# Six convolutions of a conv stack: shared products in convolutions 0, 2 and 4, and pairs handed over by DMA or by GpSimd

## The chip, the cores and the metric

The kernel runs on all 8 NeuronCores of one Trainium2 chip. Each core computes one of the 8 images and exchanges nothing with the others. The time is device microseconds of the slowest core.

## The reference

The input x is 8 images of 16 channels, 512 rows and 512 columns, float32. Three layers follow one another, each

```
out = relu(conv3x3(x, w1) + b1)
out = conv3x3(out, w2) + b2
x   = out + x
```

with "same" padding and 16 channels in and out: six convolutions in all, numbered 0 to 5 here. Convolutions 0, 2 and 4 end in a ReLU, 1, 3 and 5 in the addition of the residual. The last layer adds a bias to every element that depends on its row and column: nd = log(|c * rel| + 1) / (log(|c * pos| + 1) + eps) with rel = max(row - column, 0) and pos the row, but at least the threshold; h = relu(nd * W1 + b1), 32 wide; bias = h W2 + b2, one value for each channel.

## The kernel before

**Tiles.** Level L is the input of convolution L (level 0 is x, level 6 the output). A convolution goes down the image in 32 steps k. A step makes 128 partitions x 2 strips x 512 columns: two halves of 64 partitions, each with two pairs of rows of 16 channels, and two strips of the image. Each level is held twice, as `near` and `far`, rings of `NEAR[L]` and `FAR[L]` steps of [128, 2, 514]. Two of the four quadrants (32 partitions) of `far(L, k)` are overwritten with the same quadrants of `near(L, k + 1)`: this is a "pair" being handed on. TensorE then finds four adjacent rows in 64 partitions.

**TensorE.** A turn (c, k) of `conv` makes, for four output quadrants f and two halves h, three products, one for each column shift. Half of the quadrants read `near(c, k)`, half read `far(c, k)`. A product is 64 rows x 32 columns of weights by 512 columns in float32, which takes two passes of one tile; the eight tiles of the array work side by side. Convolution 5 first adds the position bias to its sums: `position` multiplies `hidden` by w2, one more product for each tile. The sums go to one of four pairs of PSUM banks (`SUMS = 4`).

**Levels.** ScalarE (`relu_level`) writes near (L339) and far (L344) of levels 1, 3 and 5 from PSUM. VectorE (`residual_level`) writes levels 2, 4 and the output from PSUM and the old level's far (L405) and copies near to far (L415). ScalarE also makes `hidden` for each step of convolution 5 (`hidden_rows`, L328), once the position products of the step before have read it. GpSimd does nothing but `hand_on`: two copies of 32 partitions x 1024 elements for each pair (L296).

**Order.** `JOBS`, the order of the 192 turns, comes from `order()`, which takes the turn that can start first by its own costs (1.0 for a turn, 1.33 in convolution 5, and a lag of 3.0 to the next convolution). Every engine goes through `JOBS` in this order. (c, k) needs (c - 1, k + 1). In the middle of the run the order goes round 5, 4, 3, 2, 1, with 0 in most rounds: `5.21 4.23 3.25 2.27 0.30 5.22 4.24 3.26 1.29 0.31`. SP's queue holds all other transfers: x (`load_near`, `load_far`), weights, the output, and `keep`, which saves parts of each level's step 0 for the last pair.

## Time and profile before

| | |
|---|---|
| median of 3 runs | 547.21 us (547.09 to 547.24) |
| profiled execution | 549.66 us |
| its span, slowest core (core 0) | 547.8 us; the others 544.6 to 547.0 |
| mean granted TensorE clock of the core | 0.995 |
| busy share: TensorE, GpSimd, ScalarE, VectorE | 98%, 67%, 51%, 32% |
| moved by DMA | 54.7 MB, 100 GB/s on average |

The span runs from the first to the last instruction of the slowest core. Times within it are counted from its start. PE is TensorE's matmul, PEld its weight load, DVE VectorE, ACT ScalarE, POOL GpSimd, SP SyncE. A matmul's duration holds the time until its results are written, so durations on one tile overlap; the distance of starts is what a pass costs.

### The profile page before, as it was taken

How to read it: one execution, taken by the hardware profiler on the slowest of the kernel's cores; microseconds unless marked ns; L12 is line 12 of the kernel's file. 1: busy time of each engine (PE TensorE's matmuls, PEld its weight loads, DVE VectorE, ACT ScalarE, POOL GpSimd, SP SyncE). 2: the span in 40 equal slices, each digit the busy share in tenths (PEclk: the TensorE clock that was granted, in tenths of full speed). 3: DMA queues.
4: the chain of work that ended last, by engine and by line, in shares of the span. 5: the costliest groups of instructions: out<-in, count | busy, mean ns of one | idle time of the engine just before them, and what ended most of it. 6: DMA issues, size and time to landing. Idle time of an engine off the chain costs nothing.

```text
span 547.8 us, 21242 instructions; the slowest of 8 cores (544.6 to 547.8 us)
## 1 busy us (share of the span) xinstructions
PE 537.3 (98%) x9792; PEld 354.2 (65%) x9792; DVE 172.9 (32%) x170; ACT 277.7 (51%) x324; POOL 364.8 (67%) x336
## 2 busy tenths in 40 slices
PE   7999999999999999999999999999999999999995
PEld 1344666677677776667777777777777677664441
DVE  0152433423233232232332322333323323342322
ACT  1534465454644646446444456445464564446562
POOL 0366778676668666766668666686666867687571
PEclk9989999999999999999999999999999999999999
DMA  8985332222332233322332223322233011101112
GB/s 225 288 257 149 99 98 80 80 87 93 119 113 98 79 117 118 116 80 80 118 117 79 79 79 117 118 79 79 85 114 116 2 41 41 77 5 41 79 41 116
DMA packets 24072, 54.73 MB, mean 100 GB/s; under 512 B 2064, under 2 KB 2832, under 8 KB 23984
## 3 DMA queue, kind: packets, MB, share of 16 engines
q1 hardware_dynamic: 23696, 53.18, 29.2%
q8 instruction: 77, 1.26, 1.0%
q10 hardware_dynamic: 288, 0.20, 0.2%
q14 instruction: 11, 0.09, 0.1%
HBM read 35.28 MB, written 16.78 MB: 95 GB/s over the span
## 4 chain that ended last, share of the span: by engine, by line
PE 94%; DMA 2%; ACT 1%; SPq 1%; POOL 0%; DVE 0%; issue 0%; ACTq 0%; POOLq 0%
PE ps L271 89%; PE ps L231 5%; DMA far<-x 2%; ACT hidden L328 1%; ACT near L339 0%; SPq L166 0%; POOL far L296 0%; SPq L169 0%; DVE out_tile L405 0%; ACT far L344 0%; ACTq L100 0%; POOLq L290 0%
## 5 line engine op out<-in xcount | busy, mean ns | idle before, releaser
L271 PE MATMUL ps<-far,w_sb 64*32 64x512 f32 x4608 | 496.8, 591 | 1.9 <-DMA far<-x 1.4
L271 PE MATMUL ps<-near,w_sb 64*32 64x512 f32 x4608 | 485.4, 591 | 1.2 <-DMA near<-x 1.2
L296 POOL COPY far<-near 32x1024 f32<-32x1024 f32 x310 | 353.7, 1141 | 170.6 <-ACT near L339 105.1
L271 PEld LDWEIGHTS ps<-near,w_sb 64*32 64x32 f32 x4608 | 204.9, 106 | 111.4 <-issue 55.5
L339 ACT ACTIVATE near<-ps,small_sb 128x1024 f32<-128x1024 f32 x96 | 106.9, 1114 | 245.9 <-PE ps L271 245.9
L271 PEld LDWEIGHTS ps<-far,w_sb 64*32 64x32 f32 x4608 | 180.1, 106 | 57.0 <-issue 26.9
L405 DVE SCALAR_TENSOR_TENSOR near<-ps,small_sb,far 128x1024 f32<-128x1024 f32 x64 | 82.2, 1284 | 237.4 <-PE ps L271 237.4
L344 ACT ACTIVATE far<-ps,small_sb 128x1024 f32<-128x1024 f32 x96 | 106.3, 1107 | 0.0
L328 ACT ACTIVATE hidden<-large_sb,small_sb 128x512 f32<-128x512 f32 (+40 forms) x128 | 74.1, 653 | 14.1 <-PE ps L231 14.1
L405 DVE SCALAR_TENSOR_TENSOR out_tile<-ps,final_bias,far 128x1024 f32<-128x1024 f32 x32 | 41.1, 1284 | 116.9 <-PE ps L271 116.9
L231 PE MATMUL ps<-hidden,large_sb 64*32 64x512 f32 x512 | 51.6, 589 | 1.2 <-ACT hidden L328 1.2
L415 DVE COPY far<-near 128x1024 f32<-128x1024 f32 x64 | 45.7, 714 | 8.1 <-DVE near L405 0.6
L231 PEld LDWEIGHTS ps<-hidden,large_sb 64*32 64x32 f32 x512 | 23.3, 106 | 14.7 <-issue 9.6
L296 POOL COPY far<-kept 32x1024 f32<-32x1024 f32 x10 | 10.3, 1034 | 0.5
L279 PE MATMUL ps<-zeros 64*32 64x512 f32 x64 | 5.7, 869 | 1.5 <-DVE zeros L417 1.5
L279 PEld LDWEIGHTS ps<-zeros 64*32 64x32 f32 x64 | 1.4, 148 | 4.9 <-issue 3.4
L419 DVE TENSOR_TENSOR final_bias<-small_sb 128x1 f32<-128x1 f32 x1 | 0.2, 160 | 7.0 <-DMA small_sb<-small 7.0
L350 ACT ACT_TABLE_LOAD x1 | 1.3, 1283 | 1.6 <-PEq L502 1.6
L368 DVE TENSOR_TENSOR magnitude<-small_sb 128x1 f32<-128x1 f32 x1 | 0.8, 810 | 1.2 <-DMA large_sb<-large 1.2
L382 DVE RECIPROCAL large_sb<-large_sb 128x128 f32<-128x128 f32 x1 | 1.0, 952 | 0.0
L314 ACT ACTIVATE large_sb<-large_sb 128x894 f32<-128x894 f32 x1 | 0.9, 950 | 0.0
L417 DVE MEMSET zeros<- 128x512 f32 x1 | 0.5, 485 | 0.9 <-PEq L502 0.9
(14 smaller groups left out, 3.8 us busy)
## 6 DMA issues: line engine op xcount, KB each, us to landing
near<-x SPq DMA_DIRECT2D x32, 512.0 KB, 5.1
far<-x SPq DMA_DIRECT2D x32, 512.0 KB, 4.5
out<-out_tile SPq DMA_DIRECT2D x32, 512.0 KB, 2.6
w_sb<-weights SPq DMA_DIRECT2D x5, 192.0 KB, 8.9
kept<-near SPq DMA_DIRECT2D x14, 64.2 KB, 2.5
large_sb<-large SPq DMA_DIRECT2D x1, 527.0 KB, 7.5
kept<-near SPq DMA_DIRECT2D x3, 128.5 KB, 4.2
w_sb<-weights ACTq DMA_DIRECT2D x1, 192.0 KB, 3.1
```

The source lines that it names most:

```text
L231: mm = pe.matmul(to[quad(f), h, :], w2[half(h), :], hidden[half(h), f, :], start=True, stop=False)
L271: mm = pe.matmul(to[quad(f), h, :], w, src[half(h), f // 2, shift:shift + COLS], start=(shift == 0 and L < CONVS), stop=(shift == 2))
L279: pe.matmul(ps[quad(f), 6 + h, :], zeros[half(h), 0:Q], zeros[half(h), :], start=True, stop=True)
L296: made = nc.gpsimd.tensor_copy(out=far(L, k)[q, :, 1:COLS + 1], in_=src[q, :, 1:COLS + 1])
L314: nc.scalar.activation(dist_sb, dist_sb, ACT.Ln, bias=1.0).then_inc(prep_a, 1)
L328: made = nc.scalar.activation(hidden[:, f, 0:width], dist_sb[:, at:at + width], ACT.Relu, bias=b1, scale=row_sb[:, which:which + 1])
L339: nc.scalar.activation(near(L, k)[:, :, 1:COLS + 1], sums(j), ACT.Relu, bias=bias_sb[:, c:c + 1]).then_inc(near_made[L], 1)
L344: nc.scalar.activation(far(L, k)[:, :, 1:COLS + 1], sums(j), ACT.Relu, bias=bias_sb[:, c:c + 1]).then_inc(far_made[L], 1)
L350: nc.scalar.activation(magnitude[:, 3:4], zeros[:, 0:1], ACT.Ln, bias=1.0)
L382: nc.vector.reciprocal(row_sb, row_sb).then_inc(prep_v, 1)
L405: nc.vector.scalar_tensor_tensor(out=to, in0=sums(j), scalar=bias, in1=far(L - 2, k)[:, :, 1:COLS + 1], op0=ALU.add, op1=ALU.add).then_inc ...
L415: nc.vector.tensor_copy(out=far(L, k)[:, :, 1:COLS + 1], in_=to).then_inc(far_made[L], 1)
```

## The change

**Shared products.** In convolutions 0, 2 and 4 (`SHARED`) the columns are split into even (E) and odd (O) ones. With weights a, b, c for the three shifts, an even output is b(E+O) + aO' + (c-b)O and an odd one b(E+O) + (a-b)E + cE'. The product b(E+O), of 256 columns, is made once in a PSUM tile of its own (`shared`); each output then takes two products of 256 columns. That is five products of half width where there were three of full width. What this adds:

- Levels 0, 2 and 4 are stored with the even columns first and the odd ones behind (`by_parity`); x and the output have this layout in memory too.
- Sums E+O of near and far: for level 0 both by GpSimd (`input_sums`), for levels 2 and 4 near by VectorE (in `residual_level`), far by GpSimd after the pair has arrived (`complete_sums`).
- Differences of weights by VectorE, once for each shared convolution (`weight_sums`).
- `shared` takes one pair of banks of PSUM, so three are left for sums (`SUMS = 3`). ScalarE reads it with the bias into `shared_sb` (`read_shared`), VectorE adds it to both halves of the sums and writes near (`add_shared`), ScalarE applies the ReLU in place and copies near to far. Before, ScalarE wrote both from PSUM.
- `residual_level` works strip by strip, with two operations instead of one.

**Pairs.** SP's queue holds `keep` and, in turns 25 to 167, the pairs, as two transfers of 32 partitions x 4112 bytes each. In the first 25 and the last 24 turns GpSimd copies them as before. `keep` writes to memory and no longer to SBUF. All other transfers move to ScalarE's queue (`transfers`), issued after a ReLU level. The output is written over `far` of level 4 and stored from there. far of x for steps 3 and 4 and the weights of convolution 2 are issued later than before: after turns of convolution 0.

**Order.** The lags are now 2.0, 3.0, 3.0, 3.5 and 2.5, a shared turn costs 0.83; the rings change as the diff shows. The middle of the order goes round `5.7 0.17 4.9 3.11 2.13 1.15`, the first 31 turns are `0.0 0.1 0.2 1.0 0.3 1.1 0.4 2.0 1.2 0.5 2.1 1.3 0.6 3.0 2.2 1.4 0.7 3.1 2.3 1.5 0.8 4.0 3.2 2.4 1.6 0.9 4.1 3.3 2.5 1.7 5.0`, and the last are `5.26 4.28 3.30 5.27 4.29 3.31 5.28 4.30 4.31 5.29 5.30 5.31`.

```diff
+PLANE = COLS // 2
 TILES = 4
+SHARED = (0, 2, 4)
 TURNED = (0, 0, 1, 1, 0, 0, 1)
-NEAR = (3, 3, 3, 2, 2, 3)
-FAR = (5, 3, 4, 2, 4, 3)
-SUMS = 4
-ORING = 2
-KEPT = (None, 0, 0, 1, 1, 2)
-LAG = 3.0
+NEAR = (3, 3, 2, 2, 2, 3)
+FAR = (5, 3, 4, 2, 5, 3)
+SUMS = 3
+PAIR_SUMS = 2
+NEAR_SUMS = {0: 3, 2: 2, 4: 2}
+LAG = (2.0, 3.0, 3.0, 3.5, 2.5)
...
+def by_pool(j, L):
+    return j < 25 or j >= 168
+SHARED_TURNS = {job: n for n, job in enumerate(job for job in JOBS if job[0] in SHARED)}
...
+            def hand_on(L, k):
+                sp.wait_ge(far_made[L], k + 1)
+                if k < STEPS - 1:
+                    sp.wait_ge(near_made[L], k + 2)
+                else:
+                    sp.wait_ge(kept_in[L], 48 if L % 2 else 64)
+                for i, q in enumerate((quad(TURNED[L]), quad(2 + TURNED[L]))):
+                    src = near(L, k + 1)[q, :, :] if k < STEPS - 1 else kept[L][i]
+                    sp.dma_start(far(L, k)[q, :, :], src).then_inc(next_in[L][k % FAR[L]], 16)
...
+            for j, (c, k) in enumerate(JOBS):
                 L = c + 1
-                if c == 0 and k + NEAR[0] < STEPS:
-                    sp.wait_ge(conv_done[0], k + 1)
-                    load_near(k + NEAR[0])
-                if c == 0 and k == 0:
-                    load_far(4)
-                elif c == 0 and k < 3:
-                    load_weights(k + 1)
-                elif c == 1 and k == 1:
-                    sp.dma_start(large_sb[:, :], large).then_inc(large_in, 16)
-                elif c == 1 and 2 <= k < 4:
-                    load_weights(k + 2)
                 if L < CONVS and k == 0:
                     keep(L)
-                if c == 1 and k + FAR[0] < STEPS:
-                    sp.wait_ge(conv_done[0], k + 1)
-                    sp.wait_ge(near_made[2], k + 1)
-                    load_far(k + FAR[0])
-                if L == CONVS:
-                    sp.wait_ge(near_made[L], k + 1)
-                    sp.dma_start(out[k], out_tile[:, k % ORING, :, :]).then_inc(out_stored[k % ORING], 16)
-            for i in range(ORING):
-                sp.wait_ge(out_stored[i], 16 * (STEPS // ORING))
+                if L < CONVS and k > 0 and not by_pool(j, L):
+                    hand_on(L, k - 1)
+                if L < CONVS and k == STEPS - 1:
+                    hand_on(L, k)
...
+            def wait_banks(j, c, k):
+                if j >= SUMS:
+                    before, at = JOBS[j - SUMS]
+                    if before in SHARED:
+                        pe.wait_ge(added[before], at + 1)
+                    else:
+                        pe.wait_ge(near_made[before + 1], at + 1)
+                        if before % 2 == 0:
+                            pe.wait_ge(far_made[before + 1], at + 1)
+                if c in SHARED and SHARED_TURNS[c, k] > 0:
+                    pe.wait_ge(shared_read, SHARED_TURNS[c, k])
+            def columns(c):
+                if c not in SHARED:
+                    return [(i, i, 0, COLS, i == 0, i == 2) for i in range(3)]
+                return [(0, PLANE, 0, PLANE, True, False), (3, PLANE + 1, 0, PLANE, False, True), None,
+                        (4, 0, PLANE, PLANE, True, False), (2, 1, PLANE, PLANE, False, True)]
...
+                for n, step in enumerate(columns(c)):
                     for t in range(2):
-                        if shift == 0 and t == 0:
-                            wait_near(c, k)
-                        if shift == 0 and t == 1:
-                            wait_far(c, k)
-                        src = far(c, k) if t else near(c, k)
+                        if n == 0:
+                            (wait_far if t else wait_near)(c, k)
+                        if step is None:
+                            pe.wait_ge(far_sums_made[c] if t else near_sums_made[c], k + 1)
+                            src = far_sums[c][:, k % PAIR_SUMS, :, :] if t else near_sums[c][:, k % NEAR_SUMS[c], :, :]
+                            i, first, at, count, start, stop = 1, 0, 0, PLANE, True, True
+                        else:
+                            src = far(c, k) if t else near(c, k)
+                            i, first, at, count, start, stop = step
                         for f in range(TILES):
                             if parity(L, f) != t:
                                 continue
                             for h in range(2):
-                                w = w_sb[half(h), c, t, 1 if seam(c, k, h, f) else 0, shift, :]
-                                mm = pe.matmul(to[quad(f), h, :], w, src[half(h), f // 2, shift:shift + COLS],
-                                               start=(shift == 0 and L < CONVS), stop=(shift == 2))
+                                end = 1 if seam(c, k, h, f) else 0
+                                tile = shared[quad(f), h, :] if step is None else to[quad(f), h, at:at + count]
+                                mm = pe.matmul(tile, w_sb[c][half(h), i, t, end, :],
+                                               src[half(h), f // 2, first:first + count],
+                                               start=start and L < CONVS, stop=stop)
+                    if step is None:
+                        mm.then_inc(shared_done, 1)
...
+            def pair_sums(L, src, to):
+                both = by_parity(L, src)
+                return nc.gpsimd.tensor_tensor(to, both[:, :, 0, :], both[:, :, 1, :], ALU.add)
+            def input_sums(k, quads_before):
+                if quads_before is not None:
+                    pool.wait_ge(*quads_before)
+                if k >= NEAR_SUMS[0]:
+                    pool.wait_ge(conv_done[0], k - NEAR_SUMS[0] + 1)
+                pool.wait_ge(x_near_in[k % NEAR[0]], 16 * (k // NEAR[0] + 1))
+                pair_sums(0, near(0, k), near_sums[0][:, k % NEAR_SUMS[0], :, :]).then_inc(near_sums_made[0], 1)
+                if k >= PAIR_SUMS:
+                    pool.wait_ge(conv_done[0], k - PAIR_SUMS + 1)
+                pool.wait_ge(x_far_in[k % FAR[0]], 16 * (k // FAR[0] + 1))
+                pair_sums(0, far(0, k), far_sums[0][:, k % PAIR_SUMS, :, :]).then_inc(far_sums_made[0], 1)
...
+            def complete_sums(L, k, quads_before):
+                if quads_before is not None:
+                    pool.wait_ge(*quads_before)
+                pool.wait_ge(*next_done(L, k))
+                if k >= PAIR_SUMS:
+                    pool.wait_ge(conv_done[L], k - PAIR_SUMS + 1)
+                pair_sums(L, far(L, k), far_sums[L][:, k % PAIR_SUMS, :, :]).then_inc(far_sums_made[L], 1)
...
+            quads_before = sums_before = None
+            if 0 in SHARED:
+                input_sums(0, None)
+            for j, (c, k) in enumerate(JOBS):
+                L = c + 1
+                if c == 0 and 0 in SHARED and k + 1 < STEPS:
+                    input_sums(k + 1, quads_before)
+                    sums_before = far_sums_made[0], k + 2
+                if L < CONVS and k > 0 and by_pool(j, L):
+                    hand_on(L, k - 1, sums_before)
+                    quads_before = next_done(L, k - 1)
+                if L in SHARED and k > 0:
+                    complete_sums(L, k - 1, quads_before)
+                    sums_before = far_sums_made[L], k
+                if L in SHARED and k == STEPS - 1:
+                    complete_sums(L, k, None)
+                    sums_before = far_sums_made[L], k + 1
...
+            def read_shared(c, k):
+                n = SHARED_TURNS[c, k]
+                act.wait_ge(shared_done, n + 1)
+                if n >= 2:
+                    before, at = list(SHARED_TURNS)[n - 2]
+                    act.wait_ge(added[before], at + 1)
+                nc.scalar.activation(shared_sb[:, n % 2, :, :], shared, ACT.Identity,
+                                     bias=bias_sb[:, c:c + 1]).then_inc(shared_read, 1)
...
+                    read_shared(c, k)
+                    act.wait_ge(added[c], k + 1)
+                    nc.scalar.activation(to, to, ACT.Relu).then_inc(near_made[L], 1)
+                    act.wait_ge(near_made[L], k + 1)
...
+                if c in SHARED:
+                    nc.scalar.activation(far(L, k)[:, :, 1:COLS + 1], to, ACT.Copy).then_inc(far_made[L], 1)
+                else:
+                    nc.scalar.activation(far(L, k)[:, :, 1:COLS + 1], sums(j), ACT.Relu,
+                                         bias=bias_sb[:, c:c + 1]).then_inc(far_made[L], 1)
...
+            def transfers(c, k):
+                if c == 0 and k + NEAR[0] < STEPS:
+                    act.wait_ge(conv_done[0], k + 1)
+                    if 0 in SHARED:
+                        act.wait_ge(near_sums_made[0], k + 1)
+                    load_near(k + NEAR[0])
+                if c == 0 and k + 3 < FAR[0]:
+                    load_far(k + 3)
+                if c == 0 and k < 2:
+                    load_weights(k + 2)
+                if c == 1 and k + FAR[0] < STEPS:
+                    act.wait_ge(conv_done[0], k + 1)
+                    act.wait_ge(near_made[2], k + 1)
+                    if 0 in SHARED:
+                        act.wait_ge(far_sums_made[0], k + 1)
+                    load_far(k + FAR[0])
+                if c == 1 and k == 1:
+                    act.dma_start(large_sb[:, :], large).then_inc(large_in, 16)
+                if c == 1 and 2 <= k < 4:
+                    load_weights(k + 2)
+                if c == 5:
+                    act.wait_ge(near_made[6], k + 1)
+                    act.dma_start(out[k], far(4, k)).then_inc(out_stored[k % FAR[4]], 16)
...
+                    for turn in JOBS[issued:j + 1]:
+                        transfers(*turn)
+                    issued = j + 1
...
+            def add_shared(j, c, k):
+                L = c + 1
+                dve.wait_ge(conv_done[c], k + 1)
+                if k >= NEAR[L]:
+                    dve.wait_ge(conv_done[L], k - NEAR[L] + 1)
+                if k == NEAR[L]:
+                    dve.wait_ge(kept_in[L], 48)
+                dve.wait_ge(shared_read, SHARED_TURNS[c, k] + 1)
+                both = shared_sb[:, SHARED_TURNS[c, k] % 2, :, :].unsqueeze(2).broadcast_to((P, 2, 2, PLANE))
+                nc.vector.tensor_tensor(by_parity(L, near(L, k)), sums_by_parity(j, c), both,
+                                        ALU.add).then_inc(added[c], 1)
...
+                for strip in range(2):
+                    part = nc.vector.scalar_tensor_tensor(
+                        out=to[:, strip, :, :], in0=sums_by_parity(j, c)[:, strip, :, :], scalar=bias,
+                        in1=old[:, strip, :, :], op0=ALU.add, op1=ALU.add)
+                part.then_inc(near_made[L], 1)
...
+                    if L in SHARED:
+                        if k >= NEAR_SUMS[L]:
+                            dve.wait_ge(conv_done[L], k - NEAR_SUMS[L] + 1)
+                        both = by_parity(L, near(L, k))
+                        nc.vector.tensor_tensor(near_sums[L][:, k % NEAR_SUMS[L], :, :], both[:, :, 0, :],
+                                                both[:, :, 1, :], ALU.add).then_inc(near_sums_made[L], 1)
```

## Rows read from the trace of the kernel before

**Rows 1.** The page: busy times, and the chain that ended last.

```profile
PE 537.3 (98%) x9792; PEld 354.2 (65%) x9792; DVE 172.9 (32%) x170; ACT 277.7 (51%) x324; POOL 364.8 (67%) x336
...
PE 94%; DMA 2%; ACT 1%; SPq 1%; POOL 0%; DVE 0%; issue 0%; ACTq 0%; POOLq 0%
```

**Rows 2.** Windows: busy us of each engine (instructions), granted clock, DMA share, GB/s.

```profile
0.00:97.20 97.20, 92.65 (x1580) 47.33 (x1588) 28.13 (x34) 45.58 (x48) 56.77 (x66) 0.97 0.58 169
97.20:480.00 382.80, 382.80 (x7143) 275.74 (x7134) 124.55 (x119) 198.56 (x234) 265.70 (x234) 1.00 0.26 90
480.00:543.20 63.20, 61.86 (x1089) 31.10 (x1074) 18.93 (x18) 33.51 (x42) 42.34 (x38) 1.00 0.13 52
543.20:547.80 4.60, 0.00 (x0) 0.00 (x0) 1.25 (x1) 0.00 (x0) 0.00 (x0) 1.00 0.28 114
```

**Rows 3.** Timeline of the first turn: start us, us, engine, line, tiles, count.

```profile
10.74 0.61 PE L271 MATMUL ps<-near,w_sb 64*32 64x512 f32 x4
12.45 0.61 PE L271 MATMUL ps<-near,w_sb 64*32 64x512 f32 x4
...
11.14 0.13 PEld L271 LDWEIGHTS ps<-far,w_sb 64*32 64x32 f32 x4 [0.27 <-issue]
11.17 0.12 PEld L271 LDWEIGHTS ps<-near,w_sb 64*32 64x32 f32 x4
...
13.19 1.11 ACT L339 ACTIVATE near<-ps,small_sb 128x1024 f32<-128x1024 f32 x1 [10.06 <-PE ps L271]
```

**Rows 4.** Timeline of the middle: ScalarE, VectorE, SP.

```profile
300.80 1.11 ACT L339 ACTIVATE near<-ps,small_sb 128x1024 f32<-128x1024 f32 x1 [3.10 <-PE ps L271]
301.81 1.11 ACT L344 ACTIVATE far<-ps,small_sb 128x1024 f32<-128x1024 f32 x1
304.17 2.27 ACT L328 ACTIVATE hidden<-large_sb,small_sb 128x188 f32<-128x188 f32 x4 [1.25 <-PE ps L231]
...
303.38 1.28 DVE L405 SCALAR_TENSOR_TENSOR near<-ps,small_sb,far 128x1024 f32<-128x1024 f32 x1 [3.11 <-PE ps L271]
304.79 0.70 DVE L415 COPY far<-near 128x1024 f32<-128x1024 f32 x1
306.81 1.28 DVE L405 SCALAR_TENSOR_TENSOR out_tile<-ps,final_bias,far 128x1024 f32<-128x1024 f32 x1 [1.32 <-PE ps L271]
...
308.12 0.34 SPq L221 DMA_DIRECT2D out<-out_tile  x1
```

**Rows 5.** Timeline of the middle: GpSimd, with and without a VectorE copy beside it.

```profile
304.79 2.67 POOL L296 COPY far<-near 32x1024 f32<-32x1024 f32 x2 [0.38 <-DVE near L405]
310.56 2.11 POOL L296 COPY far<-near 32x1024 f32<-32x1024 f32 x2 [3.10 <-ACT near L339]
```

**Rows 6.** Groups by form: busy us, mean ns of one, idle before.

```profile
L314 ACT ACTIVATE large_sb<-large_sb 128x894 f32<-128x894 f32 x1 | 0.9, 950 | 0.0
L328 ACT ACTIVATE hidden<-large_sb,small_sb 128x508 f32<-128x508 f32 x1 | 0.8, 803 | 0.0
L328 ACT ACTIVATE hidden<-large_sb,small_sb 128x188 f32<-128x188 f32 x1 | 0.5, 543 | 1.2 <-PE ps L231 1.2
...
L419 DVE TENSOR_TENSOR final_bias<-small_sb 128x1 f32<-128x1 f32 x1 | 0.2, 160 | 7.0 <-DMA small_sb<-small 7.0
```

**Rows 7.** DMA issues: timeline of SP; a quiet stretch; the page.

```profile
74.30 0.58 SPq L182 DMA_DIRECT2D kept<-near  x1
...
kept<-near SPq DMA_DIRECT2D x1, 128.5 KB, 2.5
...
kept<-near SPq DMA_DIRECT2D x3, 128.5 KB, 4.2
```

**Rows 8.** Timeline of VectorE at the end of the ramp.

```profile
95.67 1.16 DVE L415 COPY far<-near 128x1024 f32<-128x1024 f32 x1 [0.56 <-DVE near L405]
```

**Rows 9.** Timeline of the end: ScalarE and VectorE.

```profile
532.92 2.48 ACT L328 ACTIVATE hidden<-large_sb,small_sb 128x252 f32<-128x252 f32 x4
...
543.17 1.28 DVE L405 SCALAR_TENSOR_TENSOR out_tile<-ps,final_bias,far 128x1024 f32<-128x1024 f32 x1 [2.55 <-PE ps L271]
```

186 lines of the change are left out of this document (105 added, 81 removed).

## The prediction

> **What bounds the kernel now.** I read the busy shares and the chain that ended last first: TensorE is busy 98% of the span and makes 94% of the chain [rows 1]. The windows then split the span at the ends of the first and the last turn of convolution 5: a ramp of 97.2 us, a middle of 382.8 us in which TensorE is never idle, a tail of 63.2 us and 4.6 us for the last output [rows 2]. A turn "c.k" is step k of convolution c.
>
> The price of a turn is in the start-up, where its passes stand apart. The near tiles' passes at 10.74 and 12.45 are four passes apart: each of the eight 64x32 tiles starts a 512-column pass every 0.43 us, and the weights for the next are loaded inside it, in a burst of 0.13 us for four tiles [rows 3]. A turn is three shifts of two passes: 6 x 0.43 = 2.58 us. Two neighbouring turns' consumers show the same: ScalarE begins at 300.80 and VectorE at 303.38; the next, convolution 5 with two position passes more, at 306.81, so 3.43 us [rows 4]. ScalarE begins 0.31 us after the last pass has streamed (12.45 + 0.43 against 13.19) [rows 3].
>
> After the ramp come 161 turns, 31 of them of convolution 5: 161 x 2.58 + 31 x 0.86 = 442 us. The span shows 446.0 from 97.2 to 543.2, so 4 us of waits, all in the tail. GpSimd is second with 67%; ScalarE has 51% and VectorE 32% [rows 1]. That cover is what the change spends.
>
> **TensorE's work after.** A shared turn has five half-width products on each tile where three full-width ones stood: ten 256-column passes instead of six of 512. The granted clock is 1.0 in the middle [rows 2], its 2.4 GHz level, and 512 columns at two cycles take 0.4267 us; the other 3 ns are fixed. A short pass is 0.2133 + 0.003 = 0.217 us, the turn 2.17, the saving 0.41. Its 80 weight loads must come twice as fast: a burst for four tiles takes 0.13 us of a 0.217 us pass and the other four tiles' burst runs beside it [rows 3], so they fit. Bounds: 0.213 us a pass, and 0.24 if each load left 25 ns uncovered. I take 0.217, as the fixed part is a measured row.
>
> The rows show 3 ns fixed for a pass. The Trainium skill (TensorEngine Tiling (Array Packing), Instruction Overhead) gives each matmul about 60 cycles of overhead, which speaks against halving them; at 25 ns a pass a shared turn would be 2.38 us and save 0.2, half as much. Its own result is the third rival.
>
> The written-out order puts 18 shared turns in the first 31, then 83 plain and 78 shared: 83 x 2.58 + 78 x 2.17 + 31 x 0.86 = 410 us instead of 442.
>
> **The ramp.** In turns 0 to 24 GpSimd still makes the pairs: 20 of them, two copies each, 2.11 us a pair [rows 5]. It also gets 28 sums of 512 outputs. The trace has none. The nearest row is the copy of 1024 elements, 1.03 to 1.06 us (half of 2.11), which reads as much; bounds are half of it (512 elements) and twice it, 0.53 and 2.1. I take 1.1. From the first pair, at 17.5 us in the old order, 20 x 2.1 + 24 x 1.1 = 68 us run to 86; the last sum gates 2.5, and 2.5, 1.7 and 5.0 follow: 2.17 + 2.58 + 3.44 + 0.3 = 8.5. That is 94.5. GpSimd works in program order, so it also waits for results that are themselves late: a shared level reaches it after an addition and a ReLU, 2.4 us after the product instead of 1.15, some 2 us over the first rounds. A copy of VectorE that starts while GpSimd copies stretches the pair from 2.11 to 2.67 [rows 5], 2 us more over some four meetings. 98.5 us: the 7 us that TensorE saves here are lost to GpSimd. Bounds: 88 with GpSimd never late (10.25 + 18 x 2.17 + 12 x 2.58 + 3.44 + 4 for the x loads), 122 with sums of 2.1.
>
> The Trainium skill (GPSIMD Engine Reference, 3.1 Elementwise — side-by-side cycle accounting) has 4497 ns for a sum of 2048 fp32 elements; a quarter is 1.12 us, and the ramp would be 99 by it.
>
> **The middle.** A round is 5, 0, 4, 3, 2, 1. On TensorE: 3 x 2.58 + 0.86 + 3 x 2.17 = 15.1 us; before, six turns cost 16.3. I follow one round from the end of 1, to see what gets late.
> - 5 ends at 3.44, 0 at 5.61. Its shared product is there 4 passes (0.87) earlier, at 4.74. ScalarE reads 512 elements per partition: 1.11 less 512 x 0.83 ns (the slope between 188 and 508 columns, 543 to 803 ns) = 0.68 [rows 4, 6]: done at 5.44. There is one shared buffer, so 4 waits for this read; it could have started at 5.61 - 0.31 = 5.30, so 0.2 is lost. 4 ends at 7.98.
> - The addition of 0 (VectorE, PSUM and SBUF in, like the 1.28 us row) runs 5.63 to 6.91. ReLU now reads SBUF. Nearest rows: 950 ns for 894 elements, so 1.06 for 1024; by the hidden rows 803 + 516 x 0.83 = 1.23 [rows 6]. I take 1.08, to 8.03, as neither has a scale tile. Starts are 1.01 apart for 1.11 long [rows 4], so the copy holds ScalarE until 9.15, 0.13 of handshake included (304.66 to 304.79 [rows 4]). Behind it read of 4 to 9.83, addition to 11.15, ReLU to 12.27.
> - Then the pair, by DMA. SP's queue takes pairs in the order of the turns, so a pair waits behind the one of the turn before; in this round each predecessor's level is ready first. The second transfer is issued 0.6 after the first; 128.5 KB lands 2.5 us after its issue in a quiet stretch, 4.2 in the median [rows 7]. So 3.1 to 4.8; I take 3.5, as the queue holds nothing else. The far half is there at 15.8. The next 5 needs it 0.86 after its start (position passes first), which is 0.56 after the end of 1.
>
> This loop asks for 15.8 - 0.56 = 15.2 us, TensorE for 15.1 + 0.2 = 15.3: TensorE stays ahead by a hair. ScalarE's own chain is three times (0.68 + 0.04 + 1.28 + 0.04 + 1.08 + 0.13 + 0.98 = 4.23) + 2.1 of hidden rows (2.27 less the overlap of the next start) = 14.8. VectorE: six strips of 512 at 0.72 (half of 1.28 - 0.16, plus the 0.16 of a one-element operation [rows 6]), three additions of 1.28, two copies of 0.70, two near sums of 0.72, 11.0 us; between additions 4 and 2 it has 3.0 us of work against 3.1 of ScalarE's. GpSimd has four sums. With 0.15 for meetings and late landings I put the round at 15.45. Hidden by this reckoning: ScalarE's three DMA issues, 0.34 us each like the output's, under its copy [rows 4] (uncovered: 1.0 a round); the near sums; x loads issued 2.6 us later, which have a round to land.
>
> 22 rounds of 15.45 against 15.1: 8 us of waits.
>
> The rows have VectorE's copy at 95.67 taking 1.16 instead of 0.70 beside GpSimd [rows 5, 8]. The Trainium skill (SBUF — State Buffer, SBUF: two separate sides) says that the pair of ports shared by them is an exclusive lock, taken also by a VectorE operation with two SBUF inputs, as the new near sums are. By my timeline GpSimd's four sums fall elsewhere; if each met one, a round would be up to 1 us longer.
>
> **The tail.** With one turn between 4.k and 5.(k-1), the level is ready 2.42 + 2.13 = 4.55 us after 4 ends, but wanted at 2.58 - 0.2 + 0.86 = 3.25: 1.3 twice. ScalarE's part (2 x 4.23 + 2.4 = 10.9 against 10.4) adds 0.9 in two rounds; back-to-back 4.30 and 4.31 add 0.2. The end is a chain through ScalarE: before, the last hidden rows but one start at 532.92 and the last turn ends at 543.17 [rows 9]. Counted from the end of 4.30, its level's copy and then 4.31's (each 4.23 of ScalarE) now finish at +7.6, these hidden rows (2.48) at +10.0, 5.30 to +13.8, 5.31 to +17.3, where TensorE alone needs 2.2 + 3 x 3.44 = 12.5: 4.8. Together 8.5 us. The output ends 4.9 after it.
>
> **Sum.** 98.5 + 410 + 8 + 8.5 + 4.9 = 530 us of span against 547.8: 18 less. The profiled execution took 549.66 us for its span, the median of the runs is 547.21; I take the difference over: 529.
>
> **Rivals.**
> 1. Only TensorE counts (17%): pairs land in 3.1 us and sums cost 0.53, so the ramp is 88 to 92, no wait but the 0.2: 511 to 521. For it: the middle was without a gap. Against: GpSimd works in order.
> 2. The loop of 0, 4, pair, 5 decides (14%), on the other side. If pairs land as in the median row, 4.8 instead of 3.5, a round is 16.5: 22 x 1.05 = 23 us more, 552. It decides from a round of 16.3, 0.9 us above mine. For it: loads and outputs share the DMA engines. Uncovered DMA issues on ScalarE give 16.2, 546.
> 3. Short passes cost 0.24 (6%): 96 x 0.21 = 20, part of it in waits anyway: 540 to 545. Against: 3 ns in rows 3.
> 4. Dear sums (8%): at 1.6 us the ramp is 110, 541; from 1.9 it is no gain.
>
> The forecast (522 to 537) has 50%, something between it and 545 another 5%. The range 514 to 545 leaves 2 in 10 out. Under 0.2% a measurement of this kernel tells nothing: faster 86%, same 3%, slower 11%.
>
> **What the changed profile would show.** Convolution passes of 256 columns 0.217 us apart; windows with a ramp near 98, then rounds of 15.4 us between outputs, against 16.3; TensorE idle for 3 to 5%, most of it released by the pair's DMA at 5 and by ScalarE's read at 4; GpSimd near 90% busy up to 85 us and below 35% later; ScalarE near 80%. I am wrong if outputs are more than 16 us apart, if GpSimd's sum is far from 1.1 us, or if the tail's waits pass 15 us.

## The result, and the profile after

The changed kernel takes 633.05 us (median of 4 runs, 631.36 to 635.02) against 547.15 us beside it: 1.157 times as long, 95% interval [1.154, 1.160]. The forecast was 529 us and faster; it is slower by 86 us. In some executions, of the kernel before too, some cores have a lower granted clock and take some per cent longer: times and ratios of the experiments leave these executions out (of the best version four of six, 560 to 565 us), and where only one or none was left, single cores at the full clock are compared.

The profiled execution is the one of 631.36 us. Its cores differ, as those of the kernel before did not (the view by cores: span, granted clock):

```profile
core 3: 629.6 us, clock 0.924
core 4: 602.9 us, clock 0.990
```

The windows, split as [rows 2] at the ends of the first and last turns of convolution 5 (5.0 and 5.31), with 5.22 between them, before which every round has its six turns. The columns are the stretch, its us, busy us of TensorE, of its weight loads, of VectorE, ScalarE and GpSimd (with instructions), granted clock, DMA share and GB/s. Core 3, the slowest, and under it the granted clock of its worst stretch:

```profile
0.00:120.70 120.70, 102.31 (x2158) 53.87 (x2163) 71.73 (x82) 57.20 (x66) 81.59 (x85) 0.89 0.48 148
120.70:529.10 408.40, 385.88 (x8808) 206.11 (x8803) 234.40 (x286) 229.27 (x285) 94.28 (x86) 0.93 0.57 153
529.10:624.40 95.30, 87.83 (x1920) 45.90 (x1904) 58.02 (x62) 53.06 (x70) 50.05 (x44) 0.96 0.23 77
...
84.00:246.00 162.00, 160.22 (x3344) 81.66 (x3336) 89.95 (x108) 88.88 (x110) 55.74 (x51) 0.81 0.50 134
```

Core 4, whose clock was 1.00 in the middle,

```profile
0.00:115.20 115.20, 95.59 (x2158) 48.88 (x2163) 73.74 (x82) 56.85 (x66) 82.86 (x85) 0.97 0.51 152
115.20:504.30 389.10, 362.14 (x8808) 197.86 (x8806) 235.35 (x286) 229.07 (x286) 94.46 (x86) 1.00 0.59 161
504.30:598.10 93.80, 87.30 (x1920) 47.72 (x1903) 57.40 (x63) 52.84 (x70) 49.83 (x44) 0.98 0.24 78
598.10:602.90 4.80, 0.00 (x0) 0.00 (x0) 1.40 (x2) 0.00 (x0) 0.00 (x0) 0.77 0.29 117
```

and the middle of the same core in the kernel before:

```profile
93.70:448.10 354.40, 354.40 (x6600) 190.72 (x6595) 113.36 (x108) 184.58 (x217) 247.84 (x217) 1.00 0.28 93
```

Core 4 is the one to read for mechanisms, as the clock hides nothing there. Where the same core of the kernel before had 93.7, 354.4, 92.1 and 4.4 us, it has 115.2, 389.1, 93.8 and 4.8: 58 us, of which 21 are in the ramp and 35 in the middle. It is also the fastest core. The other 27 us are the slowest core's own, and they are not the clock's alone: core 3 stood at 0.81 for 162 us, but core 7, at 0.99 in its middle, needs 404.6 us for it and 621.5 for the whole. On core 3 a round took 19.6 us while the clock was at 0.81 and 18.7 in the twelve rounds behind it.

The durations themselves came out as forecast. The timeline of TensorE has shared passes 0.21 to 0.22 us apart (core 3):

```profile
304.70 0.42 PE L315 MATMUL ps<-near,w 64*32 64x256 f32 x4
...
304.92 0.42 PE L315 MATMUL ps<-near,w 64*32 64x256 f32 x4
...
305.13 0.42 PE L315 MATMUL ps<-near,w 64*32 64x256 f32 x4
```

and the groups by line (busy, mean ns, idle before) show the addition, ReLU and GpSimd's sum where they were put: 1.28, 1.08 and 1.1 us.

```profile
L336 POOL TENSOR_TENSOR far_sums<-far 128x512 f32<-128x512 f32 x96 | 108.4, 1130 | 340.1 <-issue 321.2
L554 DVE TENSOR_TENSOR near<-ps,shared_sb 128x1024 f32<-128x1024 f32 x96 | 123.0, 1281 | 145.3 <-ACT shared_sb L425 105.3
L435 ACT ACTIVATE near<-near 128x1024 f32<-128x1024 f32 x96 | 101.6, 1059 | 161.9 <-DVE near L554 161.9
```

So the engines' work was priced right and the waits between them were not. ScalarE's timeline of a middle round (core 4) shows the first of these waits. Between the copy of level 1 and the read of convolution 4's shared sums lie three DMA issues:

```profile
282.53 1.06 ACT L448 ACTIVATE far<-near 128x1024 f32<-128x1024 f32 x1
282.61 0.34 ACTq L483 DMA_DIRECT2D far<-x  x1
283.00 0.44 ACTq L477 DMA_DIRECT2D out<-far  x1
283.54 2.36 ACTq L480 DMA_DIRECT2D near<-x  x1
286.00 0.69 ACT L425 ACTIVATE shared_sb<-ps,small_sb 128x512 f32<-128x512 f32 x1 [2.41 <-issue]
```

The first two run under the copy, as forecast; the third holds the queue for 2.36 us, and the read starts 2.41 us after the copy has ended. This is the longest of them. Over the middle the first issue takes 0.34 us each time, the second 0.82 on average (median 0.45, longest 1.84), the third 0.58 (median 0.39). On average the read starts 0.97 us late, and the addition behind it waits too (VectorE starts it at 286.82, after 5.4 us of idle time).

The second wait is the pair's. The DMA view of core 4's middle (queues with their share of the 16 engines; issues with KB and median us to landing), against [rows 7]:

```profile
q10 hardware_dynamic: 8784, 32.11, 27.0%
q8 instruction: 69, 1.13, 1.3%
...
far<-near SPq DMA_DIRECT2D x221, 128.5 KB, 3.3
out<-far ACTq DMA_DIRECT2D x22, 514.0 KB, 6.8
far<-x ACTq DMA_DIRECT2D x20, 514.0 KB, 4.5
near<-x ACTq DMA_DIRECT2D x19, 514.0 KB, 8.6
```

Taken level by level from the semaphores, the pair of level 5, which decides, is whole 5.05 us after its level (0.08 to the first issue, 0.56 to the second, 4.41 to the landing), where 3.5 was forecast; that of level 3 needs 3.65, that of level 1, right behind the transfers of x, 6.9. On average a turn of 5 takes 5.05 us instead of 3.43, so TensorE waits 1.6 us a round there; a turn of 2 takes 2.75 instead of 2.19, one of 4 2.41 instead of 2.16. 389.1 us for 22 rounds are 17.7 us each: the forecast loop of 15.2 plus 1.55 for the pair and 1.0 for the read make 17.75.

The trace also shows what the rounds would be without that traffic. The last load of x is issued at 461.8 us; the two rounds of the middle that begin after it, with pairs and outputs as before, take 15.35 us each, which is the forecast's round, and TensorE is busy throughout. Cores 3 and 7 have the same 15.3 to 15.4 us there.

```profile
473.60:504.30 30.70, 30.63 (x808) 18.16 (x806) 21.74 (x26) 20.04 (x26) 6.12 (x6) 1.00 0.50 126
```

### The profile page after: what moved, and what is told of

Same layout as the page of the kernel before. It is cut to its first block and busy times, and to the rows that moved or that the text cites. A ratio compares the mean times of both kernels' runs of the same rounds, so it can differ in the third digit from the quotient of the medians.

```text
span 629.6 us, 28285 instructions; the slowest of 8 cores (602.9 to 629.6 us)
## 1 busy us (share of the span) xinstructions
PE 576.0 (91%) x12864; PEld 305.9 (49%) x12864; DVE 365.6 (58%) x432; ACT 339.5 (54%) x420; POOL 225.9 (36%) x214
## 5 line engine op out<-in xcount | busy, mean ns | idle before, releaser
L315 PE MATMUL ps<-near,w 64*32 64x512 f32 (+1 forms) x5376 | 499.5, 499 | 13.8 <-issue 8.7
L315 PE MATMUL ps<-far,w 64*32 64x512 f32 (+1 forms) x5376 | 486.3, 502 | 25.8 <-POOL far L359 12.2
L315 PEld LDWEIGHTS ps<-near,w 64*32 64x32 f32 x5376 | 195.5, 112 | 142.7 <-issue 113.0
L315 PEld LDWEIGHTS ps<-far,w 64*32 64x32 f32 x5376 | 179.1, 110 | 135.1 <-issue 77.5
L336 POOL TENSOR_TENSOR far_sums<-far 128x512 f32<-128x512 f32 x96 | 108.4, 1130 | 340.1 <-issue 321.2
L554 DVE TENSOR_TENSOR near<-ps,shared_sb 128x1024 f32<-128x1024 f32 x96 | 123.0, 1281 | 145.3 <-ACT shared_sb L425 105.3
L435 ACT ACTIVATE near<-near 128x1024 f32<-128x1024 f32 x96 | 101.6, 1059 | 161.9 <-DVE near L554 161.9
L578 DVE SCALAR_TENSOR_TENSOR near<-ps,small_sb,far 128x512 f32<-128x512 f32 x128 | 89.9, 746 | 27.6 <-PE ps L315 27.3
L448 ACT ACTIVATE far<-near 128x1024 f32<-128x1024 f32 x96 | 101.7, 1059 | 3.0
L359 POOL COPY far<-near 32x1028 f32<-32x1028 f32 x72 | 84.2, 1169 | 39.4 <-ACT near L435 30.4
## 6 DMA issues: line engine op xcount, KB each, us to landing
far<-near SPq DMA_DIRECT2D x238, 128.5 KB, 3.6
far<-kept SPq DMA_DIRECT2D x10, 128.5 KB, 2.5
```

Of the source, the lines that this page charges most:

```text
L315: mm = pe.matmul(tile, w_sb[c][half(h), i, t, end, :], src[half(h), f // 2, first:first + count], start=start and L < CONVS, stop=stop)
L336: return nc.gpsimd.tensor_tensor(to, both[:, :, 0, :], both[:, :, 1, :], ALU.add)
L359: nc.gpsimd.tensor_copy(out=far(L, k)[q, :, :], in_=near(L, k + 1)[q, :, :]).then_inc(next_in[L][k % FAR[L]], 16)
L435: nc.scalar.activation(to, to, ACT.Relu).then_inc(near_made[L], 1)
L448: nc.scalar.activation(far(L, k)[:, :, 1:COLS + 1], to, ACT.Copy).then_inc(far_made[L], 1)
L554: nc.vector.tensor_tensor(by_parity(L, near(L, k)), sums_by_parity(j, c), both, ALU.add).then_inc(added[c], 1)
```

## The experiments

Eighteen kernels ran. Below, "middle" is the time from the end of 5.0 to that of 5.22 on core 4 unless another is named; a "stall" is a gap of over 0.5 us between the starts of two matmuls in it, counted in the trace. The kernel before has none, the change 29 on core 4 (37 us beyond the usual spacing): 13 end 0.04 us after the pair of level 5 has landed, 11 end 0.09 us after ScalarE's read of the shared sums, and 5 end at nothing that TensorE waits for. The cores of one execution differ by up to 16 us in the middle, so a table at the end of this section has all eight. Matmuls are counted as the program has them, 40 in a shared turn, 24 in a plain one, 32 in one of convolution 5; the profile shows each as two.

**Sharing or the pairs' way.** `SHARED = (0, 2, 4)` becomes `()`.

> The changed kernel with SHARED empty: plain products everywhere, no sums, no shared read, no addition; pairs by DMA in their own queue in turns 25 to 167, transfers on ScalarE's queue, three sum buffers and the new rings stay. Theory A (a round of the changed kernel is set by the loop 0, addition, ReLU, 4, addition, ReLU, pair by DMA, 5, which needs the shared products to be so long): without them the level of 4 is there 1.1 us after its product, the pair has three turns to land, and a round costs what TensorE needs, 16.3 us: 545 to 560 us. Theory B (the moved transfers and the pairs by DMA are what costs, by themselves or by the granted clock): most of the loss stays, above 590 us.

563.99 us, ratio 1.029 [1.025, 1.034], middle 366.5 us. That is just above theory A's range and far from B's. So 17 us of the loss come from the rest of the change, and sharing itself costs another 69 where it was to save 30.

**All pairs by GpSimd.**

```diff
-    return j < 25 or j >= 168
+    return True
```

> The changed kernel with all pairs by GpSimd, as in the first 25 and last 24 turns. Theory A: the pair of level 5 no longer waits behind loads and outputs in the DMA engines (2.2 us instead of 5), but GpSimd then has five pairs of 2.13 and four sums of 1.1 in a round, 15.1 us, and more where it meets VectorE on the ports: rounds of 16.5 to 17.5, GpSimd above 90% busy, 585 to 610 us. Rival (only ScalarE's DMA issues ahead of the read of 4 cost, 1.0 us a round, the pairs' way doesn't matter): 615 to 635.

610.5 us, ratio 1.116 [1.109, 1.123], at the upper edge of theory A. Faster than the change, though GpSimd is 91% busy in the middle: the pair at 5 stalls only 0.4 to 0.6 us, but 4 waits 0.8 to 1.1. DMA pairs as they are cost more than a full GpSimd.

**Three transfers apart, still in ScalarE's queue.** The output and the near x go behind the copy of 4, the far x behind that of 2.

```diff
                         for turn in JOBS[issued:j + 1]:
-                            transfers(*turn)
+                            if turn[0] != 1 or c != 4 or j < 21 or j >= 168:
+                                transfers(*turn)
+                            else:
+                                put_off.append(turn)
```

> The changed kernel with ScalarE's transfers put off in the middle: none behind the ReLU of 0; output and near load of x behind the copy of 4; far load of x behind the copy of 2. Theory A: the read of 4 follows its copy at once (now 1.0 us later on the mean), and the pair of level 5 competes with one transfer less: rounds 1.0 to 1.8 us shorter, 595 to 612 us. Rival (the pair's landing alone sets the loop, and as loads now start nearer to it, it lands later): no gain, 625 to 640.

657.1 us, more than either theory had. The read is on time (0.09 us before the copy ends) but the pair of level 5, now right behind two transfers of 514 KB, lands 6.9 us after its level, and a round takes 19.3 us. What stands just ahead of the deciding pair is worth more than ScalarE's issues.

**Little x, little output.** 16 of 128 partitions are moved.

```diff
-                act.dma_start(near(0, k), x[k, 0])
+                act.dma_start(near(0, k)[0:16], x[k, 0][0:16])
...
-                    act.dma_start(out[k], far(4, k))
+                    act.dma_start(out[k][0:16], far(4, k)[0:16])
```

> The changed kernel, but the loads of x from step 5 on and all outputs move 16 of 128 partitions only, so the result is wrong from there on; the number of transfers stays. Theory A: pairs find the DMA engines free and land 3.1 to 3.6 us after their level instead of 5.05, and no issue on ScalarE is held up: rounds of 15.3 to 15.8, 565 to 580 us, the ramp almost unchanged. Theory B (shared products, additions or the granted clock cost by themselves): rounds stay above 17, over 605 us.

The kernel leaves out the other 112 partitions of x from step 5 on and of every output. The cores at the full clock take 558 to 570 us instead of the change's 603 to 622. On core 0 the pair of level 5 lands in 3.3 us, the wait at 5 falls to 0.2, a round to 16.0. The theory's 15.3 to 15.8 was missed: the read stays 0.74 us late, and of core 0's 15 stalls 14 end with it.

**Transfers in SyncE's queue, grouped behind level 2's pair.**

```diff
-                act.dma_start(near(0, k), x[k, 0])
+                sp.dma_start(near(0, k), x[k, 0])
...
+                if by_pool(j, L) or c == 1:
+                    for turn in JOBS[issued:j + 1]:
+                        transfers(*turn)
```

> The loads of x, the weights and the stores of the output leave ScalarE's queue for SyncE's. In turns 25 to 167 the three of a round are issued together, right behind the two issues of level 2's pair. Theory (middle part): two things stretch the loop of the round, ScalarE's three issues between its copy of level 1 and its read of convolution 4's shared sums (0.97 us on core 4), and the pair of level 5, which is in flight beside those transfers (5.05 us after its level instead of 3.5). Both go: the read then starts about 0.05 us before or behind the copy's end, the pair of level 5 lands in about 3.2 us (as where x and the output were cut to 16 partitions), TensorE waits under 0.3 us at convolution 5, and a round takes 15.3 to 15.6 us (core 4 before: 17.9). 22 rounds by 2.4 us are 53: about 575 to 585 us. The pair of level 2 or 4 should land later instead (6 us or more), and cost nothing as long as it has slack. Rival: transfers only move the harm to another pair, so that a round stays at 17 us or more with the wait at convolution 2 or 4, and the time stays above 605.

587.39 us (core 4: 580.7 against 602.9). Both waits are gone: the read starts 0.09 us before the copy ends, TensorE waits 0.15 us at 5. The middle falls from 389.1 to 366.3. Yet a round takes 16.7 us, not 15.3 to 15.6: something else takes over 1 us a round.

**And the copy of level 1 behind the read of 4.**

```diff
                 if c in SHARED:
                     read_shared(c, k)
+                    while late_copies:
...
+                if c in SHARED and c == 0 and j + 1 < len(JOBS) and JOBS[j + 1][0] in SHARED:
+                    late_copies.append((L, k))
+                    return
```

> As the kernel with the transfers in SyncE's queue, and ScalarE writes level 1's copy behind its read of convolution 4's shared sums instead of ahead of it. Theory: the copy (1.06 us) leaves the loop of 0, 4, the pair and 5; if that loop still decides, a round loses up to 1.06 us, down to TensorE's own 15.1 to 15.3. Where the kernel with the transfers in SyncE's queue is already at 15.3 to 15.6 us, this one is at 15.2 to 15.4 and the whole is 1 to 5 us shorter. Rival: ScalarE's chain of the three shared turns (14.8 us forecast) or the levels' later copies decide, and nothing is gained or up to 5 us lost, with ScalarE's reads starting late.

582.59 us, middle 363.8. Little, as forecast; the loop no longer decides.

The trace shows what does. TensorE stands still mostly inside turns of 2 and 3, and mostly at the same places of the program in this kernel and in the one above. A turn of 3 waits for its operands only at its start; the stall below is 2.6 us behind that. Timeline of core 4:

```profile
270.97 0.64 PE L357 MATMUL ps<-near,w 64*32 64x512 f32 x4
...
272.56 0.10 PEld L357 LDWEIGHTS ps<-far,w 64*32 64x32 f32 x1 [1.83 <-issue]
272.56 0.61 PE L357 MATMUL ps<-far,w 64*32 64x512 f32 x1 [0.93 <-issue]
```

No releaser, only "issue": the engine had nothing to run. The DMA view of 269.9 to 271.1 us has the queues full, and in them one packet of instructions:

```profile
q1 hardware_dynamic: 119, 0.43, 89.7%
q8 instruction: 1, 0.02, 4.6%
```

That packet (16 KB) is in at 270.93, 1.63 us before TensorE goes on. Of the 16 stalls of this core's middle (16 us in all) 15 end 1.2 to 1.7 us after such a packet; the other ends with ScalarE's read. One packet comes in 5.3 us, so chance would put one or two of 16 there. That the packets are TensorE's follows from their number: 69 in this middle and 52 in that of the kernel before, where TensorE has 17624 and 13195 records, so 255 and 254 for each. Of the change's own 29 stalls on core 4 only the 5 that end at no wait are of this kind (7 us); on the eight cores 5 to 8. With the other two waits gone, there are 9 to 15. TensorE's instructions come late through DMA engines that are full of data.

**The ramp's pairs by DMA too, then all of them.** `return j >= 168` on the kernel with the transfers in SyncE's queue; `return False` on the one with the late copy.

> As the kernel with the transfers in SyncE's queue, with the pairs of the first 25 turns by DMA too; in the last 24 they stay with GpSimd. It asks where the start's 17 to 22 us too many come from. Theory A (GpSimd in program order, 20 pair copies of 1.1 us behind sums, and VectorE's operations of two tensors in SBUF slowed from 0.69 to 1.5 us while GpSimd works): the first turn of convolution 5 ends 5 to 12 us earlier than with GpSimd's pairs (115 us on core 4 as changed). Theory B (the start is a chain of levels, and a pair by DMA of 4 us in place of GpSimd's 2.1 to 2.6 lengthens each link): it ends 5 to 10 us later. Middle and end as in the kernel with the transfers in SyncE's queue.

> As the kernel with the late copy of level 1, with every pair by DMA, in the last 24 turns too. It asks whether GpSimd's pairs are worth anything at the end, where TensorE waits for levels. If a pair by DMA lands in 3.3 us against GpSimd's 2.1 plus its place in the queue, the last 24 turns take 5 to 10 us more (98.6 us as changed from the 22nd turn of convolution 5 on core 4); if GpSimd's order and the slowed VectorE cost as much, they take the same within 3 us. The start follows the kernel with the ramp's pairs by DMA.

Ramps of 121.6 and 119.7 us on core 4 instead of 115.2 and 112.9: theory B holds in sign and size, so the ramp is a chain of levels, and a pair of GpSimd is the shorter link. With 613.1 us (ratio 1.122) and 613.8 neither is a way out; the tail stays within 3 us.

**Sharing in turns 25 to 167 alone.** In the others, six passes of 256 columns from the same parity planes, on the kernel with the late copy.

```diff
+def shares(c, k):
+    return c in SHARED and 25 <= JOBS.index((c, k)) < 168
...
+                if c in SHARED and not shares(c, k):
+                    return [(0, PLANE, 0, PLANE, True, False), (1, 0, 0, PLANE, False, False), (2, PLANE + 1, 0, PLANE, False, True),
+                            (0, 0, PLANE, PLANE, True, False), (1, PLANE + 1, PLANE, PLANE, False, False), (2, 1, PLANE, PLANE, False, True)]
```

> As the kernel with the transfers in SyncE's queue and the late copy, but convolutions 0, 2 and 4 share products only in turns 25 to 167; in the others they make six passes of 256 columns a strip from the same parity planes (2.6 us instead of 2.17), ScalarE writes both copies of their level from the sums, no pair sums are made, and GpSimd has its pairs alone. Theory: the start is long (113 to 116 us to the first end of convolution 5, against 97.2 before the change) because a shared turn's addition, read, ReLU and copy are links of the chain, VectorE's operations of two tensors in SBUF take 1.5 instead of 0.69 us beside GpSimd, and GpSimd does 24 sums between its pairs. Without these it ends at 95 to 100 us, the last part stays at 92 to 95, the middle at 16.5 us a round: 560 to 570 us. Rival: the start is long for another reason, the second half of TensorE's instructions or the levels' parity layout, and then it stays over 108 us and the whole over 575.

572.2 us, ratio 1.047 [1.041, 1.053]. The ramp is 106.9 us instead of 112.9 (eight cores: 102 to 108 instead of 112 to 116), the tail 86.2 instead of 91.9: 12 us from turns in which TensorE does more. The middle is the same on average (364 and 363 us). Less than the theory had for the ramp (95 to 100). Its windows:

```profile
0.00:106.90 106.90, 93.15 (x2396) 61.90 (x2401) 44.49 (x60) 50.77 (x49) 54.91 (x61) 0.97 0.57 158
106.90:468.00 361.10, 350.20 (x8816) 216.48 (x8808) 241.92 (x286) 230.66 (x289) 93.15 (x86) 1.00 0.67 174
468.00:554.20 86.20, 84.93 (x2080) 53.44 (x2062) 32.05 (x45) 50.16 (x59) 37.18 (x33) 1.00 0.28 90
```

**No shared products, transfers in SyncE's queue.**

> No shared products at all, pairs as in the change, the loads and stores in SyncE's queue. With them in ScalarE's queue this took 564 us, 17 above the kernel before, with 0.4 us of waits at convolution 5 and a start of 100 to 103 us. Theory: pairs that land late behind the loads cost some of it, so the middle falls from 16.7 to about 16.35 us a round (TensorE's own 2.58 x 5 + 3.43) and the whole to 550 to 557 us. Rival: nothing in it hangs on the queue, and it stays at 560 to 566.

558.1 us, ratio 1.020 [1.017, 1.023], 6 less than with ScalarE's queue, just above the theory's range. The DMA engines are as busy as in the kernel with the late copy (0.67 and 0.66), and there is one stall on this core. Full engines alone don't starve TensorE: a turn has 24 matmuls here. The middle (361.3) gained 5 of the 7 us that the theory had.

**The three transfers apart, in SyncE's queue**: the output behind the pair of level 1, near x behind that of level 3, far x behind that of level 2.

> As the kernel with the late copy and the transfers in SyncE's queue (16.5 us a round, middle 364 us on core 4), but the three transfers of a round are issued apart: the store of the output behind the pair of level 1 (turn of 0), the load of near x behind that of level 3 (turn of 2), that of far x behind that of level 2 (turn of 1). In that kernel 16 of 16 stalls of TensorE's matmuls over 0.5 us in the middle end 1.2 to 1.7 us after a 16 KB packet of instructions has arrived, at the same places of the program in two kernels, with every operand ready. Theory: TensorE's instructions come late because the 16 DMA engines are busy without a break for 6 to 8 us behind the three transfers of 514 KB. Apart, the gaps shrink or fall to under 8 in number, and a round takes 15.5 to 16.2 us (the middle 341 to 357). Rival: the load as such, not its grouping, delays them, or the store now delays the pair of level 5; then the middle stays at 360 or rises.

573.6 us, ratio 1.050 [1.046, 1.055]; 11 stalls instead of 16, the middle 357.8 instead of 363.8 on core 4, just outside the theory's range, and 354 instead of 363 on average of the eight cores, inside it. All 11 stalls end 1.2 to 1.5 us after an instruction packet.

**Little x and output there.** 16 of 128 partitions, as above, on the kernel with the late copy.

> As the kernel with the late copy and the transfers in SyncE's queue, with 16 of 128 partitions of x from step 5 on and of the outputs moved. Takes the data away from beside TensorE's instructions and leaves all else. Theory (instructions late behind the data): the stalls over 0.5 us in the middle fall from 16 to under 5 and a round takes 15.2 to 15.6 us (middle 334 to 343, against 364). Rival (the gaps are TensorE's own, by the number of instructions per microsecond, whatever the DMA engines do): the gaps stay at 12 or more and a round over 16.2 us.

553.1 us, ratio 1.011 [1.008, 1.013]. No stall on any core, a middle of 337.7 us (337 to 338 on all eight), 15.35 a round:

```profile
112.20:449.90 337.70, 337.29 (x8816) 203.40 (x8808) 246.84 (x287) 227.97 (x288) 95.06 (x86) 1.00 0.47 103
```

TensorE has the same 8816 matmuls as in the kernel with the late copy. This is the forecast's round of 15.45 us; what stood between was data. The pair of level 5 is not what changed: it landed 3.6 us after its level in both.

**TensorE's wait for the bank of the shared sums just ahead of the shared step**, on spread transfers and plain ends.

```diff
-                if shares(c, k) and SHARED_TURNS[c, k] > 0:      # at the start of the turn
-                    pe.wait_ge(shared_read, SHARED_TURNS[c, k])
+                        if step is None and t == 0 and SHARED_TURNS[c, k] > 0:
+                            pe.wait_ge(shared_read, SHARED_TURNS[c, k])
```

> Shared products in turns 25 to 167 alone, the three transfers of a round spread in SyncE's queue, ScalarE's copy of level 1 behind the read of convolution 4, and TensorE's wait for the bank of the shared sums moved from the start of a turn to just ahead of its shared step (two direct steps, 0.43 us, later). Theory: the 0.3 to 0.5 us that convolution 4 loses each round behind ScalarE's read of 0's shared sums go (22 rounds: 7 to 11 us), the spread gives the 6 us of middle that it gave before, the plain start 5 to 7 us: middle 345 to 352 us, the whole 555 to 562 us. Rival: the wait only moves, TensorE's queue fills behind it later in the turn, and the whole is 562 to 570.

555.9 us, ratio 1.015 [1.012, 1.018], middle 350.3 us, where the spread kernel had 357.8. Inside the theory's ranges. The usual turn of 4 takes 2.16 us instead of 2.41, which is 5.5 us over the middle; on average of the eight cores the middle gains less, 352 instead of 354.

**Pairs of levels 1 and 3 by GpSimd as well.**

```diff
-    return j < 25 or j >= 168
+    return j < 25 or j >= 168 or L in (1, 3)
```

> As the kernel with the later bank wait, with the pairs of levels 1 and 3 by GpSimd throughout; those of 2, 4 and 5 stay with DMA in the middle. Takes 0.51 MB a round from the DMA engines (of 2.8) and adds about 4.5 us of copies to GpSimd's 6.6 us of sums. Theory (traffic delays TensorE's instructions): stalls over 0.5 us fall from 11 or 12 to under 8, and the middle is 3 to 8 us shorter. Rival: GpSimd's copies slow VectorE's operations of two tensors in SBUF and come late in its program order; the middle is longer by 3 us or more.

0.988 [0.985, 0.991] of the kernel before: 539.55 to 541.83 us. 3 to 6 stalls on the eight cores instead of 10 to 14; core 4's middle is 337.4 us, the average of the eight 339 instead of 352, a larger gain than forecast:

```profile
105.60:443.00 337.40, 335.99 (x8811) 252.42 (x8805) 257.00 (x286) 229.81 (x291) 197.15 (x175) 1.00 0.55 152
```

**Traffic added to the kernel before.**

```diff
+                if 25 <= JOBS.index((c, k)) < 168:
+                    sp.dma_start(extra[JOBS.index((c, k))], x[k, 0][0:48]).then_inc(extra_moved, 16)
```

> The kernel before, with a transfer of 192 KB a turn from x to memory that nothing reads added in turns 25 to 167 (1.2 MB a round, as much as the change adds with its pairs and wider rows). Nothing waits for it but the queue and the end. Theory A (traffic alone makes TensorE's instructions late): where the kernel before has no stall of TensorE over 0.5 us in the middle, 5 or more appear, each 1 to 2 us behind a packet of instructions, and it takes 5 to 20 us more. Theory B (only with the shorter matmuls, which use up instructions 1.6 times as fast): no such stalls, and within 3 us of before, unless loads of x come late.

Ratio 1.005 [1.003, 1.008], 3 us more, one stall (0 to 2 on the eight cores). Theory B holds: a DMA share of 0.58 instead of 0.28 does nearly nothing to a kernel with 24 matmuls a turn:

```profile
94.60:449.50 354.90, 354.03 (x6596) 250.51 (x6589) 113.39 (x108) 184.45 (x217) 247.39 (x217) 1.00 0.58 166
```

**Sharing in 2 and 4 alone.** `return c in (2, 4) and ...` on the kernel with the later bank wait.

> As the kernel with the later bank wait, with shared products in convolutions 2 and 4 alone; convolution 0 makes six passes of 256 columns (48 matmuls instead of 40, 2.6 us instead of 2.17), and GpSimd and VectorE lose its sums and its addition. TensorE's own round is 0.43 us longer (15.5). Theory: most of what sharing in 0 gives is kept, since TensorE decides; a round is 0.2 to 0.5 us longer, the whole 4 to 10 us longer than there. Rival: with the loop of 0, 4, pair and 5 shorter by a read and an addition (and TensorE's waits at 4 gone) it is the same or up to 5 us faster.

565.1 us, ratio 1.033 [1.030, 1.035], 9 us more than with sharing in all three, inside the theory's range. Core 4 alone misleads here: its middle is 18 us longer (368.1), but the average of the eight is 362 against 352, and TensorE's own work grew by 9.5. The stalls are about as many (8 to 16 against 10 to 14).

**Two edits alone on the change**: transfers in SyncE's queue, grouped, and pairs of 1 and 3 by GpSimd.

> The changed kernel with two edits: loads and stores in SyncE's queue (grouped behind level 2's pair), and the pairs of levels 1 and 3 by GpSimd in the middle too. Theory: TensorE's instructions are less often late (fewer than 9 stalls over 0.5 us in the middle, against 14 to 16 with all pairs by DMA) and the middle of core 4 falls from 366 us to 350 to 358; start (115) and end as there; the whole 572 to 580 us. Rival: GpSimd's copies are late in its order, as in the kernel with all pairs by GpSimd (611 us), and the middle stays at 366 or over.

588.0 us, ratio 1.073 [1.065, 1.080], middle 367.1 us with 21 stalls. The theory missed and so did my reading of traffic: the share of the DMA engines is 0.54, as in the version of 541 us, but the transfers are grouped. Its rival named the right middle, but not the reason: TensorE waits 0.03 us at 5, and the time is in the stalls. With the transfers grouped, two pairs fewer took 2 us off the middle (364 against 366 on average of the eight cores); apart, 13. The two pairs of kernels differ in the late copy, the plain ends and the bank wait too, so that the grouping makes this difference is argued, not shown. Shown is that the mean share of the engines doesn't decide: with all pairs by GpSimd and the transfers grouped in ScalarE's queue it is 0.31, and still 5 to 7 stalls on a core end behind an instruction packet. What lies just ahead of the packet may.

**A third pair by GpSimd**, `L in (1, 2, 3)`.

> As the kernel with the pairs of levels 1 and 3 by GpSimd (541 us; GpSimd 58% busy in the middle, DMA engines 55%, a round 15.4 us on core 4), with that of level 2 by GpSimd too. Theory: TensorE is at its own 15.1 to 15.3 already within 0.3 us, so at most 3 us are left to gain: 538 to 542 us. Rival: GpSimd now has 13 us of a 15.4 us round in program order, level 2's sums come late at convolution 2 and VectorE is slowed: 545 to 565 us.

0.985 [0.983, 0.988] of the kernel before, 539.0 us; middle 337.7 us, GpSimd 73% busy. The best version, 8 us below the kernel before. The first theory held.

**All eight cores.** The middle on the cores at the full clock, the DMA share of the core read, and the stalls of a core that end 1.15 to 1.75 us after an instruction packet and at no wait for the pair of level 5 or for the shared read:

| kernel | middle, us | average | DMA share | such stalls |
|---|---|---|---|---|
| before | 354 | 354 | 0.28 | 0 |
| before, traffic added | 354 to 355 | 354 | 0.58 | 0 to 2 |
| change | 389 to 405 | 395 | 0.59 | 5 to 8 |
| no sharing | 360 to 367 | 365 | 0.64 | 0 |
| no sharing, SyncE's queue | 359 to 361 | 360 | 0.67 | 0 to 1 |
| all pairs by GpSimd | 376 to 382 | 380 | 0.31 | 5 to 7 |
| little x and output | 349 to 353 | 351 | 0.44 | 0 |
| transfers in SyncE's queue, grouped | 363 to 371 | 366 | 0.66 | 10 to 16 |
| the same, pairs of 1 and 3 by GpSimd | 356 to 372 | 364 | 0.54 | 11 to 14 |
| grouped, late copy | 360 to 371 | 363 | 0.66 | 9 to 15 |
| and little x and output | 337 to 338 | 338 | 0.47 | 0 |
| late copy, transfers apart | 349 to 358 | 354 | 0.68 | 6 to 13 |
| and plain ends, later bank wait | 349 to 356 | 352 | 0.69 | 9 to 13 |
| and pairs of 1 and 3 by GpSimd | 337 to 344 | 339 | 0.55 | 3 to 5 |
| and that of 2 | 335 to 339 | 338 | 0.47 | 0 to 3 |

## Why the prediction was wrong

Right: what TensorE does in a shared turn (2.17 us), and with it 15.1 us a round; the durations of addition, ReLU and sums; the round of 15.45 us itself, once data is away (15.35), in the change's own last rounds too. The third rival, a short pass of 0.24 us, falls with them. The Trainium skill (TensorEngine Tiling (Array Packing), Instruction Overhead) has about 60 cycles for each matmul; with eight tiles at work the passes stand 0.21 to 0.22 us apart, and no such cost shows in them.

Against its own terms, core 4 took 17 us more in the ramp (115.2 for 98.5), 49 in the middle (17.7 us a round for 15.45) and 8 in the tail, and the slowest core another 27.

Wrong:

1. "So 3.1 to 4.8; I take 3.5, as the queue holds nothing else." A queue of its own shares the 16 DMA engines, and the round moves 2.8 MB instead of 1.5. 5.05 us on core 4, so past the end of the range, and 34 us over the 22 rounds. This is rival 2, with its condition met and more, so dearer than the 552 that I gave it; it also held the dearer pair and the uncovered issues on ScalarE as alternatives, and both came.
2. "ScalarE's three DMA issues, 0.34 us each like the output's, under its copy." The three take 1.75 us on average, not 1.02: one of the last two is at times held for up to 2.4 us. The read comes 0.97 us a round late, 21 us. Moving the transfers to SyncE's queue ended both waits and took 23 us from the middle, not 55, because stalls for instructions grew from 5 to 8 on a core to 10 to 16.
3. Not in the sum at all: the instructions. I counted weight loads against the pass and found that they fit; that 200 matmuls come in 15.1 us instead of 152 in 16.3 was not set against what brings them. On average of the eight cores the middle of 363 us became 354 with the transfers apart, 352 with the later bank wait and 339 with two pairs fewer by DMA; with x and the output cut it became 338 at once. Traffic decides this as a whole; how much of it acts through late instructions and how much otherwise is not shown, as the counted stalls are 16 of some 26 us.
4. "There is one shared buffer, so 4 waits for this read [...] 0.2 is lost." It is 0.25 us in the usual turn of 4, because the wait stood at the start of the turn, and in the change the turn of 2 waits for the late read of 4 in the same way, 0.56 us.
5. The ramp, 98.5 forecast and 115 to 121 measured. GpSimd is busy for 82.9 us on core 4, where 20 pairs of 2.1, 28 sums of 1.1 and 2 us for meetings make 75; it also stood idle for levels that came late, and VectorE was not on my path. In the ramp its near sums take 1.40 us and its copies 0.98, in the middle 0.77 and 0.71 (groups of core 4, ramp, then middle):

```profile
L597 DVE TENSOR_TENSOR near_sums<-near 128x512 f32<-128x512 f32 x12 | 16.8, 1396 | 0.0
L591 DVE COPY far<-near 128x1026 f32<-128x1026 f32 x12 | 11.8, 980 | 0.8
...
L597 DVE TENSOR_TENSOR near_sums<-near 128x512 f32<-128x512 f32 x44 | 33.7, 767 | 0.0
L591 DVE COPY far<-near 128x1026 f32<-128x1026 f32 x44 | 31.2, 710 | 5.7
```

   GpSimd is 72% busy in the one and 24% in the other. That is the meeting which I wrote "falls elsewhere"; in the middle it did, in the ramp it did not. VectorE's addition, which reads PSUM and one tensor in SBUF, takes 1.27 us in the ramp and 1.30 in the middle. The Trainium skill (SBUF — State Buffer, SBUF: two separate sides) has an exclusive lock on ports that GpSimd shares with VectorE's operations of two SBUF inputs; the trace agrees, as those grow and the addition does not. That the lock makes the ramp long was only argued; measured is that turns without shared products take 6 us off it on core 4, and that 7.5 us more (101.2 against 93.7) remain with no sharing at all. Those stay open: the three banks' sets instead of four, the loads' order and the new keeping of rows were not tried apart.
6. The tail's waits were 8.5 us by forecast. From 5.22 to 5.31 TensorE has 77.6 us of work by the forecast's prices and took 93.8, so the waits are 16. With plain turns it took 86.2: sharing there costs 7.6 us and saves nothing.
7. The slowest core: the sum went by one core with the clock at 1.0. Core 3 had 0.81 for 162 us, and is 27 us behind core 4; but core 7 is 19 us behind it with the full clock nearly throughout, and has 42 stalls where core 4 has 29. So the clock's part is a minor one, about 1 us a round while it lasted, and the rest is waits that differ from core to core. In each of the change's four executions at least two cores had a mean of 0.94 or less, in the profiled one of the kernel before none was under 0.99. What lowered it was not tried.

The signs that I named spoke clearly. Two that were to prove me wrong came: rounds of 17.7 us (more than 16) and 16 us of waits in the tail (more than 15); the third, GpSimd's sum, was right at 1.13. TensorE was idle for 9%. ScalarE was busy for 59% in the middle where I had near 80%, but that figure was a slip: its chain of 14.8 us counts VectorE's three additions, in which ScalarE waits.

## What to carry to other kernels

When a change shortens an engine's work, put the same factor on what feeds it: the rate at which its instructions come, the transfers just ahead of the one that gates, the queue in which a critical instruction stands behind DMA issues. When the cores of a chip run the same program, read all of them before a difference of a few us is believed: two of the comparisons here came out otherwise on one core than on eight. Price a transfer from a stretch with the traffic that will be there, not from a quiet one; and when bytes can't be saved, keep the bursts short and apart. Where waits and not work set the time, as in a ramp or a tail, leave the plain form.

## What the runs showed of the hardware

- TensorE's instructions arrive in packets of 16 KB, one for some 255 records, through the same DMA engines as data. Of 16 stalls over 0.5 us in a middle, 15 end 1.2 to 1.7 us after such a packet. They need both many matmuls (13 per us; at 9 per us and a share of 0.58 or 0.67 there were none to two on a core) and data in the way (9 to 16 on a core with the transfers grouped in SyncE's queue, 6 to 13 apart, 3 to 5 apart and with two pairs fewer, none with x and the output cut to an eighth).
- Of three DMA issues in a row in ScalarE's queue the first always took 0.34 us, the second 0.82 on average and up to 1.84, the third 0.58 and up to 2.36.
- A transfer of 128.5 KB took 3.3 us from its issue to its landing in the change's middle (median; 4.4 on average for the pair of level 5) and 2.4 where x and the output were cut.
- VectorE's addition of two tensors in SBUF (512 elements) took 1.40 us on average while GpSimd was 72% busy and 0.77 while it was 24% busy; its addition with one input in PSUM took 1.27 and 1.30.
- Cores of one chip with the same program had granted clocks from 0.924 to 0.990 in one execution and spans from 602.9 to 629.6 us; those at 0.98 or more had 602.9 to 621.5.
